# Zero fills in pieces between the loads of x, and the lane offsets copied in the middle of a step, in a graph convolution kernel with a top-1 expert layer

### What is the reference?

```python
def gnn(x, W, edge_row, edge_col, edge_val):          # edge_row = src, edge_col = dst
    support = jnp.matmul(x, W)
    msgs = support[edge_col] * edge_val[:, None]
    return jax.ops.segment_sum(msgs, edge_row, num_segments=12500)

x = x + gnn(layernorm(x), L0_gnn_W, src, dst, edge_weight)
# top-1 of 8 experts, capacity 1.25, tokens scattered into buf[expert, slot]
x = x + ffn(layernorm(x)[None], gate_w, gate_b, w1, b1, w2, b2)[0]
```

### What does the change do?

SyncE no longer issues all fills of `buf` (13) and `bounce` (14 and one for the last block) ahead of the group loop. It issues the first piece of `buf` and the piece for the last block there; in the loop, each group issues its load of x, then one piece of `bounce` and one of `buf`, and then waits to store its group. ScalarE copies the first chunk's offsets ahead of the loop. In step c it copies the offsets of chunk c+1, after the first copy of prefix counts where the step has one and otherwise first, where it had copied those of chunk c at the start of step c, behind all the work of step c-1.

```diff
             for i in range(3):
                 sp.wait_ge(s_edge[i], 48)
-            for n in range(BUF_PARTS):
+
+            def fill_buf(n):
                 sp.dma_start(flat[n, :, :, :], zero[:, 0:BUF_RUN].rearrange("p (a f) -> p a f", a=1)
                              .to_broadcast([P, flat.shape[2], BUF_RUN])).then_inc(s_bufz, 16)
 
-            for b in range(0, BLOCKS, GB):
+            def fill_bounce(g):
+                b = g * GB
                 n = min(GB, BLOCKS - 1 - b)
                 sp.dma_start(bounce[b * BCAP:(b + n) * BCAP, :].rearrange("(b r) w -> b (r w)", r=BCAP)[:, FLOOR * MW:]
                              .rearrange("b (p f) -> p b f", p=P),
                              zero[:, 0:MW].rearrange("p (a f) -> p a f", a=1).to_broadcast([P, n, MW])).then_inc(s_fill, 16)
+            # the three waits for s_edge stand here
+            fill_buf(0)
             sp.dma_start(bounce[(BLOCKS - 1) * BCAP:, :].rearrange("(j p) w -> p j w", p=P),
                          zero[:, 0:MW].rearrange("p (a f) -> p a f", a=1).to_broadcast([P, BPL, MW])).then_inc(s_fill, 16)
 
             for g in range(GROUPS):
                 if g + 2 < GROUPS:
                     sp.wait_ge(s_xt, (g + 1) * GB)
                     load_x(g + 2)
+                fill_bounce(g)
+                if g + 1 < BUF_PARTS:
+                    fill_buf(g + 1)
                 sp.wait_ge(s_S, (g + 1) * GB)
...
+            def take_starts(c, r):
+                act.wait_ge(b_z, c + 1)
+                since(act, b_prod, c - 1)
+                act.sem_inc(a_taken, 1)
+                nc.scalar.activation(start_h[:, r, :], ps[:, 1, 0:BLOCKS], ACT.Copy).then_inc(b_start, 1)
+
+            take_starts(0, 0)
+
             def support(it):
...
-                        act.wait_ge(b_z, c + 1)
-                        since(act, b_prod, c - 1)
-                        act.sem_inc(a_taken, 1)
-                        nc.scalar.activation(start_h[:, i % 2, :], ps[:, 1, 0:BLOCKS], ACT.Copy).then_inc(b_start, 1)
                         ahead = not (last and h == 1)
                         if ahead and j < HALF // 2:
                             take_prefix(it * SWEEP + (h + 1) * HALF + 2 * j, (1 - h) * HALF + 2 * j)
+                        if not (last and i == SWEEP - 1):
+                            take_starts(c + 1, (i + 1) % 2)
```

More of the change, by code:

```diff
@@ L486, in _ @@
             flat = buf.rearrange("r w -> (r w)").rearrange("(n p q f) -> n p q f", n=BUF_PARTS, p=P, f=BUF_RUN)
-            for i in range(3):
-                sp.wait_ge(s_edge[i], 48)
-            for n in range(BUF_PARTS):
+            def fill_buf(n):
                 sp.dma_start(flat[n, :, :, :], zero[:, 0:BUF_RUN].rearrange("p (a f) -> p a f", a=1)
                              .to_broadcast([P, flat.shape[2], BUF_RUN])).then_inc(s_bufz, 16)
-            for b in range(0, BLOCKS, GB):
+            def fill_bounce(g):
+                b = g * GB
                 n = min(GB, BLOCKS - 1 - b)
@@ L498, in _ @@
                              zero[:, 0:MW].rearrange("p (a f) -> p a f", a=1).to_broadcast([P, n, MW])).then_inc(s_fill, 16)
+            for i in range(3):
+                sp.wait_ge(s_edge[i], 48)
+            fill_buf(0)
             sp.dma_start(bounce[(BLOCKS - 1) * BCAP:, :].rearrange("(j p) w -> p j w", p=P),
```

### What does the profiler show before the change?

One profiled execution on the slowest core, in us unless ns is written; L12 is line 12 of the kernel. 1 busy time (PEld: TensorE's weight loads), 2 busy tenths in 40 slices (PEclk: granted clock), 3 DMA queues, 4 the chain that ended last, 5 costly groups with the idle time before them and its releaser, 6 DMA issues.

```text
span 3015.8 us, 61680 instructions
## 1 busy us (share of the span) xinstructions
PE 2611.9 (87%) x18983; PEld 2307.4 (77%) x18984; DVE 2209.2 (73%) x6085; ACT 1077.9 (36%) x2261; POOL 1383.6 (46%) x1365
## 2 busy tenths in 40 slices
PE   2517777779999999979999999999999699989996
PEld 2416666668888888868888888888889587878895
DVE  7516676688888888858888888898845477766775
ACT  0304444456666666640000000000056354544552
POOL 1101111146666666665555555555537334232333
PEclk7859999999999999989999999999955799999998
DMA  9982222179999999999888888888772222221221
GB/s 323 404 327 99 73 85 97 62 273 357 354 361 350 365 357 357 357 339 373 302 265 268 267 266 263 264 267 265 255 248 82 94 79 76 72 72 36 78 72 38
DMA packets 277508, 674.24 MB, mean 224 GB/s; under 512 B 44619, under 2 KB 112860, under 8 KB 277327
## 3 DMA queue, kind: packets, MB, share of 16 engines
q0 software_dynamic: 145920, 469.77, 44.0%
q1 hardware_dynamic: 131407, 202.33, 19.5%
HBM read 351.44 MB, written 376.23 MB: 241 GB/s over the span
## 4 chain that ended last, share of the span: by engine, by line
PE 65%; ACT 7%; DVE 4%; issue 3%; DMA 1%; DVEq 1%; POOL 1%; ACTq 0%; POOLq 0%; SPq 0%
PE ps L1699 28%; PE ps L1667 13%; PE ps L1803 8%; PE ps L1790 6%; ACT msg L1405 5%; PE ps L1656 3%; PE ps L1752 2%; PE ps L1645 2%; PE ps L1736 1%; ACT h L1487 1%; ACT hT L1493 1%; DMA fin_rows<-buf 1%; PE ps L1769 0%; DVE guard L1292 0%; DVE guard L1283 0%
## 5 line engine op out<-in xcount | busy, mean ns | idle before, releaser
L1699 PE MATMUL ps<-msg 128*128 128x256 f32 x3920 | 849.0, 380 | 15.9 <-DVE msg L1096 15.9
L1699 PEld LDWEIGHTS ps<-msg 128*128 128x128 f32 x3920 | 746.7, 191 | 118.1 <-DVE msg L1096 16.1
L703 POOL DMA_INDIRECT msg<-bounce,take_ring x490 | 489.7, 999 | 357.4 <-issue 353.7
L685 POOL DMA_INDIRECT bounce<-msg,put x448 | 484.3, 1081 | 242.5 <-ACT msg L1405 129.0
L1667 PE MATMUL ps<-win,oht 128*128 128x256 f32 x3584 | 542.2, 294 | 48.9 <-ACT msg L1405 48.9
L1405 ACT ACTIVATE msg<-ps 128x512 f32<-128x512 f32 x896 | 487.4, 596 | 238.4 <-PE ps L1667 238.4
L1096 DVE TENSOR_SCALAR msg<-iota,codes,msg 128x128 f32<-128x128 f32 x1960 | 551.2, 356 | 18.0
L1667 PEld LDWEIGHTS ps<-win,oht 128*128 128x128 f32 x3584 | 457.1, 189 | 94.5 <-ACT msg L1405 85.9
L1059 DVE TENSOR_SCALAR oht<-ps,iota_p 128x512 fp32r<-128x512 f32 x448 | 305.3, 744 | 117.9 <-PE ps L1656 117.9
L1317 ACT ACTIVATE sd<-ve 128x7 f32<-128x7 f32 x28 | 6.0, 214 | 884.3 <-DVE ve L804 884.3
L666 POOL TENSOR_TENSOR sout<-swhole,sout 128x256 fp32r<-128x256 f32 x98 | 71.2, 727 | 526.6 <-ACT swhole L1349 526.6
(11 more groups left out here) (225 smaller groups left out, 3205.5 us busy)
## 6 DMA issues: line engine op xcount, KB each, us to landing
bounce<-zero SPq DMA_DIRECT2D x13, 3612.0 KB, 32.2
win<-support_dram SPq DMA_DIRECT2D x112, 256.0 KB, 5.8
support_dram<-sout SPq DMA_DIRECT2D x14, 1792.0 KB, 6.6
buf<-zero SPq DMA_DIRECT2D x13, 1280.0 KB, 14.6
fin_rows<-buf SPq DMA_DIRECT2D x32, 520.0 KB, 3.8
xin<-in_x_dram SPq DMA_DIRECT2D x13, 896.0 KB, 5.1
xr<-in_x_dram SPq DMA_DIRECT2D x13, 896.0 KB, 19.1
out_dram<-xr SPq DMA_DIRECT2D x13, 896.0 KB
```

The source lines that it names most:

```text
L685: pool.indirect_dma_start(out=bounce, out_offset=bass.IndirectOffsetOnAxis(ap=put[:, k, r:r + 1], axis=0), in_=msg[:, k * PL + r, :], in_o ...
L703: pool.indirect_dma_start(out=msg[:, slot, :], out_offset=None, in_=bounce, in_offset=bass.IndirectOffsetOnAxis(ap=take_ring[:, i // GB, i ...
L1699: done = nc.tensor.matmul(ps[:, i % 2, 0:D], oh2(slot)[:, k, :], msg[:, slot, k * D:(k + 1) * D], start=j == 0 and k == 0, stop=j == BPL - ...
```

### How long did it take before?

| | before |
|---|---|
| time, median of 3 | 3015.48 us (3013.94 to 3017.37) |
| the profiled execution's own time | 3017.98 us |
| its span | 3015.8 us |
| TensorE matmul busy | 2611.9 us (87%) |
| VectorE busy | 2209.2 us (73%) |
| GpSimd busy | 1383.6 us (46%) |
| ScalarE busy | 1077.9 us (36%) |
| mean granted TensorE clock | 0.93 |
| `bounce<-zero`, 13 issues of 3612.0 KB | 32.2 us median to landing |
| `buf<-zero`, 13 issues of 1280.0 KB | 14.6 us median to landing |
| `xin<-in_x_dram`, 13 issues of 896.0 KB | 5.1 us median to landing |

### What happened to the run time?

The kernel now needs 5.0% less time.

| | before | changed |
|---|---|---|
| time, median | 3015.53 us (3013.94 to 3017.37) | 2866.25 us (2861.72 to 2868.92) |
| ratio | | 0.9503, 95% interval 0.9487 to 0.952 |
| span of the profiled execution | 3015.8 us | 2862.1 us |
| first `pairs<-val`, the first instruction of the message stage | 616.0 us | 462.8 us |
| last start of `start_h<-ps` | 602.9 us | 450.0 us |

149.3 us are gone by the medians, 153.7 us by the two spans, and 153.2 us of these before the message stage begins. Whatever changed, changed in the first stage.

A forecast was written before the change was run, and what follows sets the result against it. In edge sorting, one VectorE wait for x and TensorE's work with its waits for lane offsets were taken to bound time. 3015.5 - 78.7 (load wait) - 2 (clock restart) - 45 (offsets) = 2890 us, range 2862 to 2925 us.

The forecast's parts named there:

- The first wait: Edge sorting: VectorE's one idle wait for a load of x, behind all zero fills, goes entirely, saving 78.7 us.
- The 2 us more for a restart of TensorE: Edge sorting: 2 us more saved because TensorE no longer restarts at a granted clock of 0.50.
- That the pieces hide: Sorting groups: 4.9 MB of fills each, 12 us of traffic, hide in a group that takes over 30 us.
- The way to a slower kernel: Each group's load and store queue behind its fills, 12 us exposed in 14 groups: 3058 us; chance of slower 0.02.
- The full steps: Sorting's 56 full steps: TensorE's 0.76 us idle for the offsets goes in each, 42 us.
- The light steps: Light half of each group: VectorE takes over as limit, so about 5 of the other 31 us are kept.
- the term of the second part: Sorting: copying the offsets in the middle of ScalarE's step saves 45 us, after about 2 us lost elsewhere.

### Why the time fell as far as it did

**The main cause.** The change removes two waits of the first stage that have nothing to do with each other. One is a single wait of 78.7 us of VectorE, and with it of all engines, for the third load of x, which stood behind all the zero fills: with the fills in pieces alone the kernel took 2938.6 us against 3017.0 us, 78.4 us less. The other is the wait for the lane offsets, which ScalarE copied last in its step, 73.2 us of TensorE's time in all: with that copy moved as well the kernel took 2866.3 us, a further 72.3 us. Together they are the 149 us from 3015.5 to 2866.3 us (the two differences add up to 150.7, as the kernel before took 1.4 us more beside the first), which lie in the first stage but for half a microsecond of the two traces: it ends 153.2 us earlier, and the span is 153.7 us shorter.

That the second part gave almost exactly the 73.2 us of the wait is partly chance. From the run with the fills in pieces alone to the changed kernel, the sorting became 72.7 us shorter in the profiles: TensorE waited 74.6 us less for the offsets, its own busy time for the same matmuls fell by 16.2 us (342.0 to 325.8 us), and its other idle time grew by the 18.1 us that are left.

**The first wait: right.** The prediction took all 78.7 us, on the ground that the load would find only pieces long written ahead of it. It now lands in 6.0 us in the median, and the wait is 1.2 us. The 2 us more for a restart of TensorE at a granted clock of 0.50 can't be told from none: the run with the fills in pieces alone saved 78.4 us, with an interval of about 5 us on either side (0.9724 to 0.9757 of 3017 us).

The trace of the kernel before shows the cause on SyncE's own row: 14 issues of fills held it for 118.9 us, so it came to the load at 184.8 us, though the ring of x buffers was free at about 102 us, and the statistics that wait for the load started only at 208.9 us. The Trainium skill, page "DMA: Bandwidth & Descriptors", section "Queues, rings and completion order", says that on each DMA engine the descriptors of such a queue are consumed in ring order; by that rule a load issued last is taken up behind all the bytes ahead of it, and the trace agrees: the DMA engines moved 407 GB/s without a break until 200 us, and the load's data was used only after that.

**That the pieces hide: right.** With the fills in pieces alone TensorE waited 75.0 us for the offsets, against 73.2 us before, and no time was lost to the traffic beyond the noise, though the DMA share in the sorting was 0.61 in that run (0.70 to 0.80 in the changed kernel). The way to a slower kernel that the prediction named was that each group's load and store queue behind its 12 us of fills. The stores do so in the changed kernel, where they took 13.7 us to land in the median against 6.6 before, without a wait that shows. The loads do no harm even when it is provoked: with the load issued behind the pieces it took 17.3 us to land and the kernel 2866.6 us, the same.

**The full steps: right in mechanism and size.** The four full steps of a group are those in which TensorE also forms prefix counts, and the other four are the light ones. The prediction took 0.76 us of TensorE's idle time in 56 full steps, 42 us. With the copy moved in the full steps alone the kernel took 2897.8 us, 40.8 us below the 2938.6 us that it took with the fills in pieces alone.

**The light steps: the step that failed.** The prediction kept only 5 of the other 31 us and wrote off 2 more elsewhere, since VectorE was busy 8.6 to 8.9 us in 10 in the light half of a group and would take over as the limit. The light half gave 31.5 us on top of the full one (2897.8 to 2866.3 us). So the term of the second part was mis-sized, 45 us against 72.3 us measured, and the time came out near the low end of the range.

What was wrong was to read a busy share of half a group as a limit of that half. VectorE's work is not tied to the half in which TensorE needs it. Over a whole group it was busy about two thirds of the time before (40 to 41 us in 60), and it stood idle in the full half. What kept it there was the same copy of the offsets: it could not form the next chunk's product before ScalarE had copied them. Its idle time ahead of the product was 147.3 us in the kernel before and is 47.1 us in the changed one. Once they come in the middle of the step, VectorE forms the product early, and enters its full half with a lead. Three runs and the whole change, all with the fills in pieces, show this:

| copy moved in | time, us | below the fills in pieces alone | TensorE waits for the offsets | TensorE waits for VectorE's comparison | TensorE busy in the sorting | its granted clock |
|---|---|---|---|---|---|---|
| no step | 2938.6 | | 75.0 | 18.9 | 342.0 | 0.95 |
| light steps only | 2931.1 | 7.5 | 44.6 | 32.6 | 348.7 | 0.92 |
| light steps and the last full one | 2894.6 | 44.0 | 33.0 | 15.5 | 331.9 | 0.96 |
| full steps only | 2897.8 | 40.8 | 29.9 | 18.3 | 343.4 | 0.93 |
| all steps | 2866.3 | 72.3 | 0.4 | 15.5 | 325.8 | 0.95 |

The four columns on TensorE are from the profiled executions; that with the full steps only took 2904.0 us, the longest of its four. The comparison comes right behind the product in VectorE's program, so that wait shows how late VectorE is.

With the light steps only, VectorE was idle 3.28 us before the first light step's product, then busy without a gap, and there it is the limit that the prediction saw. TensorE waited 30.4 us less for the offsets, but 13.7 us came back as waits for VectorE's comparison, 6.7 us as longer busy time for the same matmuls, at a granted clock of 0.92 where it was 0.95, and about 4 us as other idle time. One more moved copy a group, that of the last full step, cut VectorE's idle time to 1.07 us and gave 36.5 us, where its own wait was 10.6 us in all. Beside that wait TensorE waited 17.1 us less for the comparison, which is VectorE's lead, and was busy 16.8 us less, with the granted clock at 0.96; its other idle time grew by some 10 us.

So the lead is shown, but not as the only thing behind the 31.5 us. TensorE's busy time fell with its idle time, and a part of that goes with the clock: all four executions with the light steps only had a mean granted clock of 0.935 to 0.936, all four with the last full step as well 0.942 to 0.944. How much of the busy time is the clock was not separated. The changed kernel has the shortest busy time at about the same clock as the run with no step moved, so the clock can't be all of it.

**The parts are nearly additive.** The moved copy alone, with the fills ahead of the loop, gave 66.8 us (2950.2 us), and the wait for the load of x grew from 78.7 to 87.2 us: what is gained ahead of a wait with a fixed end is given back in it. The two single parts sum to 145.2 us against 149.3, which is within the noise of the two.

### What carries over to other kernels?

A bulk transfer that is needed late (a fill) is to be issued in pieces behind the loads that are needed soon, not all ahead of them on the same queue; look in the trace for an engine idle once and long, ended by a small load, while the DMA share is 1, and look at the issuing engine's own row. A busy share of a short stretch is a limit only if the engine can't do that work earlier: before writing off a gain because a second engine is nearly full, average it over the whole period and ask whether the signal that comes earlier also frees that engine. Where two parts of a period depend so on each other, a change of one part alone can show a quarter of what it is worth (7.5 us alone, 31.5 us with the rest), so gains of single steps don't add up.

### What did the runs show of the hardware beyond that?

**Fills still in flight hold the engine that issues.** The issue of a 3612 KB fill took SyncE 0.56 us in the changed kernel and 8.5 us on average before (118.91 us for 14), with earlier ones still in flight. Whatever stands behind it in SyncE's program, the load above all, is not even issued.

**VectorE and GpSimd now get in each other's way.** They overlap at other places of the step than before. Timeline of the changed kernel:

```profile
275.26 1.82 POOL L673 TENSOR_TENSOR sout<-swhole,sout 128x256 fp32r<-128x256 f32 x1 [6.26 <-ACT swhole L1356]
...
275.62 0.87 DVE L945 TENSOR_TENSOR ohb<-ohb,start_h 128x1372 f16<-128x1372 f16 x1
276.40 0.82 DVE L950 TENSOR_SCALAR ridge<-iota_r,excl 128x512 f16<-128x512 f16 x1
```

GpSimd's addition takes 1.82 us here, with VectorE's product beside it, and VectorE's comparison 0.82 us just behind; over the whole run they take 722 to 2035 ns and 340 to 890 ns, where the kernel before had 722 to 762 ns and 339 to 349 ns. It is the moved copy that brings this and not the traffic of the fills: with the fills in pieces alone the longest were 762 and 353 ns, with the copy moved alone 2033 and 852 ns. The same instructions keep VectorE busy 20 us longer in all (2229.3 against 2209.2 us) and GpSimd 11 us (1394.2 against 1383.6 us). The Trainium skill, page "SBUF — State Buffer", section "SBUF: two separate sides", says that VectorE and GpSimd share one pair of ports to SBUF, and that a VectorE instruction with two inputs in SBUF, or in a mode with two ports, and a GpSimd instruction that reads SBUF hold it one at a time, each for its whole length. The longer times where the two overlap agree with it; that whichever starts first has the ports can't be read here, as the addition starts 0.36 us ahead of the product and is still the one that takes longer. What this costs in the end was not measured; with VectorE busy 51 to 54 us in 60 in this stage, some of it may stand in the time.
